# Graph layer with scatter-add: SP's gathered tiles split into two units, the last one handled behind all passes

## What was changed

SP's tiles become eleven (tiles 185 to 195, 1320 rows), and GpSimd gathers 185. They are two units: tiles 185 to 191, centred in the third pass from the end and scaled in the second from the end, and tiles 192 to 195, the last batch's own, which are summed, centred, scaled and used behind all passes. The indices of the two batches before are made ahead of that. The row numbers come in two transfers instead of ten, are multiplied by the row size in VectorE's fourth node step (instead of the eleventh), and SP issues 16 rows ahead of its ninth load and seven behind each load from there (before: seven behind each load from the thirteenth).

```diff
-    GT, RT = 10, 10
+    GT, RT = 10, 11
-    LATE_UNITS = [range(GF, GF + 30), range(GF + 30, G1), range(G1, T + 1)]
+    LATE_UNITS = [range(GF, GF + 30), range(GF + 30, G1), range(G1, NU * UT), range(NU * UT, T + 1)]
+    CENTRED = {0: EARLY, 1: EARLY + 1, PASSES - 3: EARLY + 2}
+    SCALED = {0: EARLY - 1, 1: EARLY, 2: EARLY + 1, PASSES - 2: EARLY + 2}
...
 # sync
             for c in range(2, 4):
                 load_x(c, c)
+            sp.dma_start(row_i[:, 0:(RT - 1) * P].rearrange("a (p t) -> a p t", p=P),
+                         src[0:T * P].rearrange("(a p t) -> a p t", a=1, p=P)[:, :, G1:T]).then_inc(row_loaded, 16)
+            sp.dma_start(row_i[:, (RT - 1) * P:(RT - 1) * P + TAIL], src[T * P:E].rearrange("(a n) -> a n", a=1))\
+              .then_inc(row_loaded, 16)
...
-            for t in range(G1, T + 1):
-                n = P if t < T else TAIL
-                ...
-                    sp.dma_start(row_i[:, (t - G1) * P:(t - G1) * P + n], rows_of).then_inc(row_loaded, 16)
...
+            sp.wait_ge(s["rows_at"], 1)
+            gather_rows(16)
             for c in range(XS, NCH):
                 load_x(c, c)
-                if c == 12:
-                    sp.wait_ge(s["rows_at"], 2)
-                if 12 <= c < FULL:
+                if c < FULL:
                     gather_rows(7)
             gather_rows(P * RT)
...
 # scalar
-            edge_pass(0, True, False, EARLY - 1, EARLY)
-            edge_pass(1, False, False, EARLY, EARLY + 1)
-            edge_pass(2, False, False, EARLY + 1)
-            with act.Fori(3, PASSES - 1) as v:
+            for v in range(3):
+                edge_pass(v, v == 0, False, SCALED.get(v), CENTRED.get(v))
+            with act.Fori(3, PASSES - 3) as v:
                 edge_pass(v, False, False)
-            edge_pass(PASSES - 1, False, True, EARLY + 2, EARLY + 2)
+            for v in range(PASSES - 3, PASSES):
+                edge_pass(v, False, v == PASSES - 1, SCALED.get(v), CENTRED.get(v))
             copy_sums(NQ - 2, NQ - 2)
+            n = EARLY + LATE - 1
+            feat_square(n, width(n))
+            feat_std(n, width(n))
             copy_sums(NQ - 1, NQ - 1)
...
 # vector
-            dve.memset(row_i[:, :], 0).then_inc(s["rows_at"], 1)
...
             for k in range(DBODY):
                 node_step(k)
+                if k == 3:
+                    dve.wait_ge(row_loaded, 32)
+                    dve.tensor_scalar(row_at[:, 0:(RT - 1) * P].rearrange("a (t p) -> a p t", p=P),
+                                      row_i[:, 0:(RT - 1) * P].rearrange("a (p t) -> a p t", p=P), float(D * 4), None, ALU.mult)
+                    dve.tensor_scalar(row_at[:, (RT - 1) * P:(RT - 1) * P + TAIL], row_i[:, (RT - 1) * P:(RT - 1) * P + TAIL],
+                                      float(D * 4), None, ALU.mult).then_inc(s["rows_at"], 1)
...
-                        if last and h == 0 and r == 0:
-                            late_landed(scaled)
-                            feat_sum(scaled, *unit(scaled))
                         products(q, k, u)
-                        if last and h == 0 and r == 0:
-                            feat_centre(scaled, *unit(scaled))
-                        if h == 1 and r == 0 and centred is not None:
+                        if centring:
                             late_landed(centred)
                             feat_sum(centred, *unit(centred))
...
-            q = NQ - 1
+                edge_pass(v, v == 0)
+            q, n = NQ - 1, EARLY + LATE - 1
+            for b in (q - 2, q - 1):
+                index_rank(b, b)
+                index_later(b, b)
+                index_carry(b, b)
+                index_out(b, b)
+            late_landed(n)
+            feat_sum(n, *unit(n))
+            feat_centre(n, *unit(n))
+            feat_var(n, unit(n)[1])
+            feat_rstd(n, unit(n)[1])
+            feat_scale(n, *unit(n))
             dve.wait_ge(s["h_done"], EARLY + LATE)
             coefs(NU, NU, BT)
             products(q, q, NU)
             sum_vectors(q, q)
             sum_scalars(q, q)
             outer_product(q, q)
             vectors(q, q)
             index_rank(q, q)
             index_later(q, q)
             index_out(q, q, True)
```

More of the change, by code:

```diff
@@ L203, in gnn_layer @@
         gathered = [sem(f"gathered{i}") for i in range(EARLY)]
-        gathered_late = [sem(f"gathered_late{i}") for i in range(LATE - 1)]
+        gathered_late = [sem(f"gathered_late{i}") for i in range(2)]
         gathered_row = [sem(f"gathered_row{i}") for i in range(RT)]
@@ L279, in _ @@
             late_rows = iter([(t, p) for t in range(G1, T + 1) for p in range(P if t < T else TAIL)])
-            nodes = []
+            OF_ROWS = (RT - 1) * P + TAIL
+            offsets = []
             def gather_rows(count):
                 for t, p in itertools.islice(late_rows, count):
[L285 to L289, removed]
+                    o = (t - G1) * P + p
+                    if o % 32 == 0:
+                        _, offsets[:] = nc.values_load_multi_w_load_instructions(
+                            row_at[0:1, o:min(o + 32, OF_ROWS)], engines=[mybir.EngineType.SP], min_val=0, max_val=(N - 1) * D * 4,
                             skip_runtime_bounds_check_because="src holds rows of x")
-                        nodes[:] = numbers
-                    sp.dma_start(xg[p:p + 1, t * D:(t + 1) * D].bitcast(u8), x_bytes[:, ds(nodes[p % 32], D * 4)])\
+                    sp.dma_start(xg[p:p + 1, t * D:(t + 1) * D].bitcast(u8), x_bytes[:, ds(offsets[o % 32], D * 4)])\
                       .then_inc(gathered_row[t - G1], 16)
+            sp.wait_ge(s["rows_at"], 1)
+            gather_rows(16)
             for c in range(XS, NCH):
                 load_x(c, c)
-                if c == 12:
-                    sp.wait_ge(s["rows_at"], 2)
-                if 12 <= c < FULL:
+                if c < FULL:
                     gather_rows(7)
@@ L523, in _, with width @@
             mlp_two(1, 1)
+            def width(n):
+                return GT if n < EARLY else len(LATE_UNITS[n - EARLY])
             def edge_pass(v, first, last, roots=None, squares=None):
@@ L534, in edge_pass @@
                         copy_sums(q - 1, kq - 1)
-                    if h == 0 and last:
-                        feat_square(squares, width(squares))
                     dst_square(q + 1, kq + 1)
-                    if h == 0 and not last and roots is not None:
+                    if h == 0 and roots is not None:
                         feat_std(roots, width(roots))
@@ L543, in edge_pass @@
                     dst_equal(q + 1, kq + 1)
-                    if h == 1 and not last and squares is not None:
+                    if h == 1 and squares is not None:
                         feat_square(squares, width(squares))
@@ L550, in edge_pass @@
                         dst_col(q + 4, kq + 4)
-                    if h == 0 and last:
-                        feat_std(roots, width(roots))
                     dst_equal(q + 2, kq + 2)
-            def width(n):
-                return GT if n < EARLY else len(LATE_UNITS[n - EARLY])
-            edge_pass(0, True, False, EARLY - 1, EARLY)
-            edge_pass(1, False, False, EARLY, EARLY + 1)
-            edge_pass(2, False, False, EARLY + 1)
-            with act.Fori(3, PASSES - 1) as v:
+            for v in range(3):
+                edge_pass(v, v == 0, False, SCALED.get(v), CENTRED.get(v))
+            with act.Fori(3, PASSES - 3) as v:
                 edge_pass(v, False, False)
-            edge_pass(PASSES - 1, False, True, EARLY + 2, EARLY + 2)
+            for v in range(PASSES - 3, PASSES):
+                edge_pass(v, False, v == PASSES - 1, SCALED.get(v), CENTRED.get(v))
             copy_sums(NQ - 2, NQ - 2)
+            n = EARLY + LATE - 1
+            feat_square(n, width(n))
+            feat_std(n, width(n))
             copy_sums(NQ - 1, NQ - 1)
@@ L945, in _ @@
             for c in range(DBODY, NCH + 2):
[L946 to L949, removed]
                 node_step(c)
@@ L1066, in unit, with edge_pass @@
                 return (n * GT, GT) if n < EARLY else (LATE_UNITS[n - EARLY][0], len(LATE_UNITS[n - EARLY]))
-            def edge_pass(v, first, last):
-                scaled = EARLY - 1 + v if v < LATE else EARLY + LATE - 1 if last else None
-                centred = EARLY + v if v < LATE - 1 else None
+            def edge_pass(v, first):
+                scaled, centred = SCALED.get(v), CENTRED.get(v)
                 for h in range(2):
                     u, ku = 2 * v + h, (h if first else h + 4)
-                    dve.wait_ge(s["h_done"], EARLY + (LATE - 1 + h if last else min(v + h - 1, LATE - 1)))
+                    dve.wait_ge(s["h_done"], EARLY - 1 + len([w for w in SCALED if w < v + h]))
                     coefs(u, ku)
@@ L1086, in edge_pass @@
                         scaling = h == 0 and scaled is not None
```

(20 more changed lines are left out.)

## What the kernel has to compute

```python
def layer(h, src, dst, sh, radial):
    t = silu(radial @ W1 + b1)                 # 8 -> 64, per edge
    t = silu(t @ W2 + b2)                      # 64 -> 64
    W00, W110, W01, W10 = split(t @ W3 + b3)   # 4 matrices of 8 x 8 per edge
    hs, hv = h[src][:, :8], h[src][:, 8:].reshape(-1, 8, 3)
    m0 = ALPHA * (hs*sh0 @ W00 + INV_SQRT3 * (hv . sh1) @ W110)
    m1 = ALPHA * ((hs @ W01) x sh1 + (hv*sh0) @ W10)
    agg = segment_sum(concat(m0, m1), dst, 100000) / 4
    return concat(hs_n @ Ws, hv_n @ Wv) / sqrt(8) + agg     # self part over all nodes

h = maximum(layernorm(x), 0)
out = x + layer(h, src, dst, edge_attr_4, edge_attr_8)
```

## The kernel as it stood

| | before |
|---|---|
| median of 3 runs | 610.87 us |
| the profiled execution: time / span | 610.19 us / 608.4 us |
| PE, PEld busy | 522.6 us (86%), 414.2 us (68%) |
| DVE, ACT busy | 412.1 us (68%), 405.7 us (67%) |
| POOL busy | 486.0 us (80%) |
| granted TensorE clock, mean | 0.817 |

### One profiled run, no edit

The page is one execution under the profiler, slowest core; times in us unless marked ns, Lnnn a source line. Parts: engine busy times, 40 slices in busy tenths (PEclk is TensorE's granted clock), DMA queues, the critical chain, the costliest instruction groups (busy, mean ns, idle before and its releaser), DMA issues.

```text
span 608.4 us, 13260 instructions
## 1 busy us (share of the span) xinstructions
PE 522.6 (86%) x3255; PEld 414.2 (68%) x3255; DVE 412.1 (68%) x1142; ACT 405.7 (67%) x1215; POOL 486.0 (80%) x391
## 2 busy tenths in 40 slices
PE   5877988888978797599999899999899999959790
PEld 4776777776865674577777677776676777736590
DVE  5686777777785775477787767777777587643820
ACT  3433555454556785589998888988888698847430
POOL 6777777777777777888888888888888888888777
PEclk9968999998988787587888788889886778866555
DMA  4654765655641111222222222222222222222222
GB/s 129 190 157 123 196 171 173 182 169 153 193 122 15 14 15 14 10 10 11 11 10 10 12 11 9 12 10 11 12 9 11 10 12 10 11 10 10 8 10 9
DMA packets 54262, 34.40 MB, mean 57 GB/s; under 512 B 37830, under 2 KB 41656, under 8 KB 54200
## 3 DMA queue, kind: packets, MB, share of 16 engines
q0 software_dynamic: 34176, 6.28, 20.2%
q1 hardware_dynamic: 12854, 14.63, 8.3%
q10 hardware_dynamic: 7170, 12.81, 5.7%
HBM read 17.59 MB, written 16.08 MB: 55 GB/s over the span
## 4 chain that ended last, share of the span: by engine, by line
SPq 62%; issue 16%; PE 8%; DVE 5%; DMA 4%; POOL 3%; ACT 1%; ACTq 0%; DVEq 0%
SPq L292 44%; SPq L288 12%; DMA xin<-in_x_dram 4%; POOL out_dram L332 3%; PE ps L713 2%; SPq L225 1%; SPq L275 1%; PE ps L616 1%; DVE oc L856 1%; DVE ps L848 1%; PE ps L586 1%; PE ps L610 1%; DVE ps L821 1%; PE ps L601 1%; PE ps L716 1%
## 5 line engine op out<-in xcount | busy, mean ns | idle before, releaser
L332 POOL DMA_INDIRECT out_dram<-sums,idx_i x196 | 306.3, 1563 | 62.0 <-issue 57.1
L319 POOL DMA_INDIRECT xg<-in_x_dram,src_all x186 | 178.8, 961 | 57.7 <-issue 56.4
L713 PE MATMUL ps<-msg,eq 128*128 128x32 f32 (+1 forms) x980 | 140.1, 295 | 13.1 <-DVE carry L993 11.2
L713 PEld LDWEIGHTS ps<-msg,eq 128*128 128x128 f32 x980 | 136.1, 217 | 14.0 <-DVE carry L993 11.6
L1017 DVE TENSOR_TENSOR prod<-ps,coef 128x256 f32<-128x256 f32 (+1 forms) x245 | 98.7, 470 | 16.6 <-PE ps L662 14.3
L486 ACT ACTIVATE dsq<-ps,dcol 128x512 f32<-128x512 f32 x196 | 87.7, 546 | 0.2 <-PE ps L675 0.2
L662 PE MATMUL ps<-w3blk,x 64*128 64x256 f32 x392 | 73.9, 509 | 0.0
L509 ACT ACTIVATE eq<-dsq,onecol 128x384 f32<-128x384 f32 x147 | 73.8, 528 | 0.0
L472 ACT ACTIVATE sums<-ps 128x132 f32<-128x132 f32 x49 | 13.7, 280 | 87.4 <-PE ps L716 64.5
L384 ACT ACTIVATE sqT<-ps 128x512 f32<-128x512 f32 (+2 forms) x50 | 29.3, 585 | 63.7 <-PE ps L601 63.4
L662 PEld LDWEIGHTS ps<-w3blk,x 64*128 64x128 f32 x392 | 44.6, 248 | 36.8 <-issue 31.8
(11 more groups left out here) (106 smaller groups left out, 832.6 us busy)
## 6 DMA issues: line engine op xcount, KB each, us to landing
xg<-in_x_dram SPq DMA_DIRECT2D x1192, 0.1 KB
xin<-in_x_dram SPq DMA_DIRECT2D x48, 256.0 KB, 2.8
out_dram<-oc ACTq DMA_DIRECT2D x48, 256.0 KB, 2.5
out_dram<-sums,idx_i POOLq DMA_INDIRECT x196, 3.1
xg<-in_x_dram,src_all POOLq DMA_INDIRECT x186, 2.5
er_all<-in_edge_attr_dram SPq DMA_DIRECT2D x1, 780.0 KB
sh_all<-in_edge_attr_dram SPq DMA_DIRECT2D x1, 390.0 KB
xin<-in_x_dram SPq DMA_DIRECT2D x1, 192.0 KB
```

Source lines behind the costliest of these rows:

```text
L319: pool.indirect_dma_start(xg[:, t * D:(t + 1) * D], None, x, bass.IndirectOffsetOnAxis(ap=src_all[:, t:t + 1], axis=0)).then_inc(signal, 16)
L332: pool.indirect_dma_start(out, bass.IndirectOffsetOnAxis(ap=idx_i[:, k % NS, a:a + 1], axis=0), sums[:, k % NS, a * DR:a * DR + D], None, ...
L713: m = pe.matmul(psSUM[:, a * DR:a * DR + n], eq[:, k % 2, o:o + P], msg[:, k % 2, b, 0:n], start=(b == a), stop=(not carried and (b == a - ...
```

## Forecast, written ahead of the run

GpSimd was taken as the bound, its gathers and scatters filling 598 of 608 us. Span 608.4 - 1.3 (gather) - 2.2 (gaps) = 604.9 us, 3.5 us less; from the 610.87 us median, 607.4 us, range 605.2 to 609.8 us.

## Timing with the edit

Faster: a run takes 0.5% less time than it did.

The changed kernel takes 608.43 us, the median of 20 runs, against 610.84 us of the kernel before in its own 20: a ratio of 0.995 with a 95% interval of 0.9933 to 0.9967, so 2.0 to 4.1 us less. Nineteen of the 20 runs lie between 606.75 and 609.60 us; one took 1063.51 us and is not in the ratio. Measured again later with 12 runs it gave 608.41 us, ratio 0.9945 (0.992 to 0.9969), beside 611.01 us of the kernel before.

What follows compares the result with a forecast made beforehand.

Steps and rivals of the forecast that it cites:

- Two gaps in GpSimd's queue close: In the last passes, GpSimd's idle times of 1.57 and 1.22 us instead of 0.30 should both close: -2.2 us.
- The cause of the gaps: In the last pass VectorE waits 9.14 us for SP's last row, before an unrelated batch's product; indexed batches hide most.
- One gather fewer: Tile 185 moves from GpSimd to SP, so GpSimd's scatters start earlier: -1.26 us.
- SP can carry 128 rows more: SP's last row lands at 570 to 575 us, last index at 588 to 593, before GpSimd's need near 596.
- The merged transfers and the dropped memset lie off GpSimd's path.: The merged transfers and dropped memset were held to be off GpSimd's path; no time was put on them.

## Review

### Why the prediction was nearly right

Forecast were 607.4 us (605.2 to 609.8 us), faster by 3.5 us; measured were 608.43 us, faster by 2.4 us.

The main cause of the gain is time won on GpSimd, in two parts: two gaps in its queue closed, and one gather taken off it. GpSimd issues the indirect DMAs that gather and scatter, 598 us of them (busy time and the 0.3 us between two) in a span of 608.4 us. The gaps alone brought 1.5 to 2.3 us in three runs, and a gather was worth 1.22 us in a run that moved four.

- *Two gaps in GpSimd's queue close; forecast -2.2 us.* Right. The profile before shows idle times of 1.57 and 1.22 us ahead of two scatters where 0.30 us is usual; after, none is longer than 0.3 us. With GpSimd's gathers left at 186 and all else of the change, the kernel took 608.99 us against 610.64 us. With only SP's rows moved forward it took 609.14 us, with only the new order 608.34 us: 1.5 to 2.3 us less, each with the gaps closed and each interval clear of zero (0.9 to 3.6, 0.7 to 3.7 and 1.6 to 4.6 us).
- *The cause of the gaps: VectorE's wait of 9.14 us for SP's last row.* Right but not whole. VectorE had a second wait, 8.31 us for ScalarE's square root of the same unit, later in the same pass. With the rows early and the old order, the wait for rows was gone, that for the root still took 7.7 us, and no gap opened. One such stall is hidden by the batches that GpSimd has in hand; two in a row were not. The timeline before shows the second wait and the two indices that GpSimd then waited for:

```profile
561.61 0.22 DVE L885 RECIPROCAL grstd<-gstd 128x10 f32<-128x10 f32 x1 [8.31 <-ACT gstd L401]
...
568.10 0.15 DVE L1007 TENSOR_TENSOR idx_i<-idx_f,trash 128x4 int32<-128x4 f32 x1
...
583.96 0.15 DVE L1007 TENSOR_TENSOR idx_i<-idx_f,trash 128x4 int32<-128x4 f32 x1
```

The scatters behind the gaps start at 568.53 and 584.39 us, each 0.28 us after its index was done. The profile puts the first gap down to the landing of an earlier scatter; the same 0.28 us at both says that it was the index there too. The second gap follows from the first: GpSimd had nothing in hand any more when VectorE waited another 3.38 us for sums from ScalarE. The eleven-tile kernel in the old order, its hand empty at that place too, showed the same gap of 1.22 us there.

- *One gather fewer, forecast -1.26 us.* Right in size, to within the scatter of the runs: with four gathers given back the kernel took 613.28 us against 608.41 us beside it, 1.22 us each.
- *SP can carry 128 rows more: last row at 570 to 575 us, last index at 588 to 593 us, GpSimd's last batch due near 596 us.* Right: 571.7 us, 592.74 us, 597.52 us (1.5 us later than forecast, as the gain was smaller), and 4.8 us to spare. It hangs on the new order: with the eleven tiles as one unit in the last pass the kernel took 644.4 us, and GpSimd stood idle for 27.45 us and 10.87 us.
- *"The merged transfers and the dropped memset lie off GpSimd's path."* This step failed, by leaving out the third thing merged, the product that turns row numbers into addresses. The old product, contiguous, took 0.80 us; the new one, which also turns the order of the 1280 numbers, takes 1.55 us; and the gather that GpSimd issues beside it takes 1.86 us instead of 0.95 us. The memset itself cost nothing that shows: GpSimd's first gather, beside it, took 1.16 us with and without it. The timelines of after and of before, that product and the gather beside it:

```profile
18.38 1.86 POOL L319 DMA_INDIRECT xg<-in_x_dram,src_all  x1 [0.30 <-issue]
...
18.56 1.55 DVE L929 TENSOR_SCALAR row_at<-row_i 1x1280 int32<-1x1280 int32 x1
...
20.55 0.95 POOL L319 DMA_INDIRECT xg<-in_x_dram,src_all  x1 [0.30 <-issue]
```

```profile
44.89 1.34 POOL L319 DMA_INDIRECT xg<-in_x_dram,src_all  x1 [0.30 <-issue]
45.30 0.80 DVE L949 TENSOR_SCALAR row_at<-row_i 1x1280 int32<-1x1280 int32 x1
46.54 0.95 POOL L319 DMA_INDIRECT xg<-in_x_dram,src_all  x1 [0.30 <-issue]
```

The gather is longer than its usual 0.95 us by 0.91 us after and by 0.39 us before. The three profiles with eleven tiles show 0.91, 1.20 and 1.14 us, the two with ten tiles and the new product (1152 numbers, 1.46 and 1.44 us) 0.67 and 0.98 us, the one with seven tiles (768 numbers, 1.00 us) 0.51 us, the two with the old product 0.39 and 0.28 us. So with eleven tiles the new product lengthens GpSimd's work by some 0.5 to 0.9 us more than the old one, early in a queue that has no idle time to make it up. The Trainium skill, page "SBUF — State Buffer", section "Who interferes with whom", tells of a port pair that VectorE and GpSimd share, which a `tensor_scalar` in a two-port mode takes whole, so that a DMA issued from GpSimd waits; these rows agree with that in direction, and no run here tells whether it is the mechanism. The old product took 0.63 ns a number and the new one 1.21 ns; in which mode either ran, the rows don't show. The product is also not the only instruction of VectorE beside which a gather is long. In all eight profiles one gather near 210 us stands beside a `scalar_tensor_tensor` of 1.15 us and takes 1.38 to 1.78 us, here after:

```profile
210.90 1.15 DVE L871 SCALAR_TENSOR_TENSOR gc<-gsum,xg 128x960 f32<-128x960 f32 x1
211.16 1.71 POOL L319 DMA_INDIRECT xg<-in_x_dram,src_all  x1 [0.30 <-issue]
```

No run had the product alone changed: that it costs the kernel what it costs the gather is argued from GpSimd never being idle. The nearest pair has ten tiles and the new order in both kernels, and differs in SP's early transfers and rows and the product: 608.99 us with them, 608.34 us without. That is 0.65 us in the direction of the term, but single runs of the two span 608.09 to 610.04 us and 607.42 to 610.32 us, so it isn't clear of noise.

With that term the sum is about -2.8 us. Both that and the forecast 3.5 us lie within the measured interval of 2.0 to 4.1 us, so the times don't tell them apart. The traces show the longer gather, but the mean of all gathers runs from 961 to 974 ns over the eight profiles, and was 961 and 969 ns in the two with the old product, against 967 ns after, so that other gathers vary as much. Why the gain was 1.1 us under the forecast, if it truly was, stays open.

### What to carry to other kernels

Where one engine's queue is full from beginning to end, count what stands in that queue: an instruction taken off it is worth its full length wherever it stood, and by the same reasoning, which no run here tested alone, an instruction of another engine that lengthens one of its own costs as much, even in the first 20 us. Put work that waits for late data behind everything that doesn't need it; a queue of finished batches hides one stall up to its depth, and a second one soon behind it shows. Before a late source is given more to carry, move its consumer: here the kernel with eleven tiles was 2.4 us faster than the one before in one order, and 34 us slower in the other.

### What the runs showed of the hardware

- In all eight profiles the indirect DMA that GpSimd was issuing beside the address product, which works on a single partition, was longer than the usual 0.95 us: by 0.28 to 0.39 us when the product took 0.80 us, 0.51 us at 1.00 us, 0.67 to 0.98 us at 1.44 to 1.46 us, and 0.91 to 1.20 us at 1.55 to 1.58 us.
- Beside a `scalar_tensor_tensor` of 1.15 us over 128x960 elements the same kind of gather took 1.38 us in the kernel before and 1.68 to 1.78 us in the seven others.
- The same 1280 integers, multiplied on one partition, took 0.80 us in their own order and 1.55 us where the product also exchanged the two dimensions.
- Two transfers in place of ten for the row numbers shortened the SP queue: the ten took 7.37 us to issue, the two 1.04 us (0.60 + 0.44 us).
